# Early loads for attention, a reordered first image, and the experts' weight chain in another place

### What is the reference?

```python
# attention (324 rows of 192 in each image: 196 patches and 128 text rows)
h = concat([tokens(x), txt], axis=1)
latent = layernorm(h) @ basis_w.T                                 # rank 64
head_mats = core / 12 + (head_residual - mean(head_residual, 0))
scores = einsum('bnr,hrs,bms->bhnm', latent, head_mats, latent) / 8
v = layernorm(h) @ value_w.T + value_b
h = h + softmax(scores) @ v                                       # by head, 16 columns each
# experts
flat = layernorm(h).reshape(-1, 192)
probs = softmax(flat @ router_w.T)
topk_probs, topk_idx = top_k(probs, 2)
running = 1 + 0.1 * (probs.sum(0) - 1) + 0.01
balanced = topk_probs / running[topk_idx]
balanced = balanced / balanced.sum(-1)
outs = silu(flat @ w1[e].T) @ w2[e].T                             # e: the two picked experts
out = h + (outs * balanced).sum(over the two)
```

### What was edited?

Attention's small weights, and the first two images' rows, are loaded while the tokenizer runs: the weights before its stores start, the rows once its first batch is stored. The buffers for them live through both stages. The transposed weights go to `ps_t` in place of `ps_m`. Image 0's queries come before its values, two couples ahead of the scores; image 1's normalized rows, transposes and latents go between image 0's couples. The clearing of `q_lo` moves from VectorE to GpSimd, and the routing constants behind the third couple. In the experts' `middle`, VectorE's `goal` and `weigh` come ahead of `x_half` and `finish`.

```diff
@@ new class Attention_inputs; tokenize, sync @@
+    def load_weights(self, q):
+        _, basis_w, core, head_residual, value_w, value_b, router_w, _ = self.sources
+        q.dma_start(self.basis_raw[:, :], basis_w).then_inc(self.w_in, 16)
...
+    def load_rows(self, q, dst, i, p, landed):
+        txt, h_dram = self.sources[0], self.sources[-1]
+        q.dma_start(dst[0:PTILE, p, 0:2, :],
+                    h_dram[bass.ds(i, 1), 0:2 * PTILE, :].rearrange("a (t p) d -> p (a t) d", t=2)).then_inc(landed[p], 16)
+        q.dma_start(dst[:, p, 2, :], txt[bass.ds(i, 1), :, :].rearrange("a p d -> (a p) d")).then_inc(landed[p], 16)
...
+            following.load_weights(sp)
             for bi in range(BATCHES):
+                if bi == 1:
+                    for u in range(SLOTS):
+                        sp.wait_ge(tok_out[u], 16 * (GRID // SLOTS))
+                    sp.wait_ge(following.front_clear, 1)
+                    for i in range(2):
+                        following.load_rows(sp, following.h_front, i, i, following.front_in)
@@ tokenize, gpsimd @@
+            pool.memset(following.h_front[:, :, :, :], 0.0).then_inc(following.front_clear, 1)
@@ attention, sync prologue @@
-                sp.wait_ge(consts, 1)
-                load(h_front, 0, 0, front_in)
...
-                load(h_front, 1, 1, front_in)
-                sp.wait_ge(consts, 2)
+                sp.wait_ge(consts, 3)
                 for i in range(2):
-                    load(h_back, i, i, back_in)
+                    inputs.load_rows(sp, h_back, i, i, back_in)
@@ attention, gpsimd @@
-            pool.memset(h_front[:, :, :, :], 0.0).then_inc(consts, 1)
-            pool.memset(h_back[:, :, :, :], 0.0).then_inc(consts, 1)
             pool.memset(ident[:, :], 0.0).then_inc(const_step, 1)
             pool.memset(eps[:, :], LN_EPS).then_inc(consts, 1)
             pool.wait_ge(const_step, 1)
             pool.affine_select(out=ident[:, :], in_=ident[:, :], compare_op=ALU.not_equal, fill=1.0,
                                base=0, pattern=[[-1, 128]], channel_multiplier=1).then_inc(consts, 1)
+            pool.memset(h_back[:, :, :, :], 0.0).then_inc(consts, 1)
+            pool.wait_ge(consts, 3)
+            pool.memset(q_lo[RANK:128, :, :].bitcast(F32), 0.0).then_inc(order_in, 1)
+            pool.wait_ge(order_in, 1)
             pool.memset(values[:, :, :, :, :], 0.0).then_inc(const_step, 1)
             pool.wait_ge(const_step, 2)
@@ attention, scalar prologue @@
                 layernorm_scale(0)
+                transposed(0)
                 act.wait_ge(mat_step, 3)
                 act.activation(mats_hi[:, :, :], residual[:, :, :], ACT.Copy).then_inc(mat_step, 1)
+                latents(0, 0, ps_q)
+                query(0, 0)
                 layernorm_scale(1)
-                for i in range(2):
-                    transposed(i)
-                    latents(i, i, ps_q)
+                query(0, 1)
                 for k in range(COUPLES):
-                    query(0, k)
+                    if k + 2 < COUPLES:
+                        query(0, k + 2)
+                    if k == FIRST_TURN:
+                        transposed(1)
+                    if k == FIRST_LATENTS:
+                        latents(1, 1, ps_m[:, 1, :])
@@ attention, vector @@
-            dve.memset(lat_one[RANK:128, :, :].bitcast(F32), 0.0).then_inc(one_row, 1)
-            dve.memset(q_lo[RANK:128, :, :].bitcast(F32), 0.0).then_inc(one_row, 1)
-            dve.wait_ge(one_row, 1)
-            dve.memset(lat_one[RANK:RANK + 1, :, :].bitcast(F32), -1.0).then_inc(one_row, 1)
-            dve.memset(q_hi[:, :, FLAT:].bitcast(F32), 0.0).then_inc(one_row, 1)
@@ attention, vector prologue @@
                 dve.tensor_reduce(mean_mat[:, :], residual[:, :, :].rearrange("p h s -> p s h"), AX, ALU.add).then_inc(mat_step, 1)
+                for part in range(4):
+                    layernorm_refine(0, part)
+                for t in range(NTILES):
+                    layernorm(0, 0, t)
+                dve.wait_ge(w_turned, 1)
+                dve.tensor_copy(basisT[:, :, :, :], ps_t[0:HALF, 0:2 * RANK].rearrange("p (k a r) -> p k a r", k=2, a=1)
+                                .to_broadcast([HALF, 2, 2, RANK])).then_inc(w_ready, 1)
                 dve.wait_ge(mat_step, 1)
                 dve.tensor_tensor(mean_mat[:, :], core_sb[:, :], mean_mat[:, :], ALU.subtract).then_inc(mat_step, 1)
                 dve.wait_ge(mat_step, 2)
                 dve.scalar_tensor_tensor(out=residual[:, :, :],
                                          in0=mean_mat[:, :].rearrange("p (a s) -> p a s", a=1).to_broadcast([128, HEADS, RANK]),
                                          scalar=1.0 / HEADS, in1=residual[:, :, :], op0=ALU.mult, op1=ALU.add).then_inc(mat_step, 1)
-                for part in range(4):
-                    layernorm_refine(0, part)
-                for t in range(NTILES):
-                    layernorm(0, 0, t)
-                dve.wait_ge(w_turned, 1)
-                dve.tensor_copy(basisT[:, :, :, :], ps_m[0:HALF, 0, 0:2 * RANK].rearrange("p (k a r) -> p k a r", k=2, a=1)
-                                .to_broadcast([HALF, 2, 2, RANK])).then_inc(w_ready, 1)
-                dve.tensor_copy(routerT[:, :, :], ps_m[0:HALF, 0, 256:256 + 2 * EXPERTS].rearrange("p (k e) -> p k e", k=2)).then_inc(w_ready, 1)
-                dve.tensor_copy(valueT[:, :, :], ps_m[0:HALF, 1, 0:2 * DIM].rearrange("p (k o) -> p k o", k=2)).then_inc(w_ready, 1)
-                layernorm_stats(1, 1)
-                layernorm_moments(1)
+                dve.tensor_copy(routerT[:, :, :], ps_t[0:HALF, 256:256 + 2 * EXPERTS].rearrange("p (k e) -> p k e", k=2)).then_inc(w_ready, 1)
+                dve.tensor_copy(valueT[:, :, :], ps_t[0:HALF, BANK:BANK + 2 * DIM].rearrange("p (k o) -> p k o", k=2)).then_inc(w_ready, 1)
                 dve.wait_ge(mat_step, 4)
                 dve.tensor_tensor(mats_lo[:, :, :], residual[:, :, :], mats_hi[:, :, :].bitcast(F32),
                                   ALU.subtract).then_inc(mat_step, 1)
+                latents(0, 0, ps_q)
+                dve.wait_ge(order_in, 1)
+                query(0, 0, 0)
+                layernorm_stats(1, 1)
+                layernorm_moments(1)
+                query(0, 0, 1)
+                dve.memset(lat_one[RANK:128, :, :].bitcast(F32), 0.0).then_inc(one_row, 1)
+                dve.wait_ge(one_row, 1)
+                dve.memset(lat_one[RANK:RANK + 1, :, :].bitcast(F32), -1.0).then_inc(one_row, 1)
+                dve.memset(q_hi[:, :, FLAT:].bitcast(F32), 0.0).then_inc(one_row, 1)
+                dve.wait_ge(consts, 4)
+                for part in range(2):
+                    value(0, 0, part)
                 for part in range(4):
                     layernorm_refine(1, part)
-                for t in range(NTILES):
-                    layernorm(1, 1, t)
-                latents(0, 0, ps_q)
-                dve.wait_ge(consts, 5)
-                for part in range(2):
-                    value(0, 0, part)
-                latents(1, 1, ps_q)
-                dve.wait_ge(one_row, 4)
-                dve.wait_ge(order_in, 6)
+                done = 0
+                for k in range(COUPLES):
+                    if k + 2 < COUPLES:
+                        query(0, 0, k + 2)
+                    while done < PAIRS and PAIR_COUPLE[done] <= k:
+                        maximum(0, 0, done, FIRST_BANKS[done % 2])
+                        done += 1
+                    if k == FIRST_TURN - 1:
+                        for t in range(NTILES):
+                            layernorm(1, 1, t)
+                    if k == FIRST_LATENTS:
+                        latents(1, 1, ps_m[:, 1, :])
+                        first_places()
+            def first_places():
+                dve.wait_ge(one_row, 3)
...
-                query(0, 0, 0)
-                done = 0
-                for k in range(COUPLES):
-                    if k + 1 < COUPLES:
-                        query(0, 0, k + 1)
-                    while done < PAIRS and PAIR_COUPLE[done] <= k:
-                        maximum(0, 0, done, FIRST_BANKS[done % 2])
-                        done += 1
@@ attention, tensor @@
-            pe.wait_ge(consts, 5)
+            pe.wait_ge(consts, 2)
...
             mm.then_inc(w_turned, 1)
-            pe.wait_ge(w_ready, 3)
@@ attention, tensor prologue @@
                 transpose_x(0)
+                pe.wait_ge(w_ready, 1)
                 latents(0, ps_q)
+                pe.wait_ge(mat_step, 5)
+                query(0, 0, 0)
+                query(0, 0, 1)
+                pe.wait_ge(w_ready, 3)
                 for c in (2, 0, 1):
                     value(0, c)
-                pe.wait_ge(v_ready, 2)
-                transpose_x(1)
-                pe.wait_ge(lat_lo, 1)
-                latents(1, ps_q)
-                pe.wait_ge(lat_lo, 2)
-                pe.wait_ge(mat_step, 5)
```

(118 more changed lines are left out.)

5 lines of the change are left out of this document (removed).

### What did one profiled run look like?

The page is one execution under the profiler, slowest core; times in us unless marked ns, Lnnn a source line. Parts: engine busy times, 40 slices in busy tenths (PEclk is TensorE's granted clock), DMA queues, the critical chain, the costliest instruction groups (busy, mean ns, idle before and its releaser), DMA issues. The chain is left out here.

```text
span 1253.7 us, 27685 instructions
## 1 busy us (share of the span) xinstructions
PE 1016.7 (81%) x7372; PEld 843.1 (67%) x7373; DVE 795.2 (63%) x2600; ACT 602.2 (48%) x1249; POOL 372.3 (30%) x561
## 2 busy tenths in 40 slices
PE   1668884678999999999999999616888888888881
PEld 1668883457777777877777777515777777777770
DVE  4569997445677767777677776409555555555560
ACT  0057882135565555555565655405344444444440
POOL 2122211000023232333333333542233333333341
PEclk9988997578999999999999999957799999999996
DMA  8460002236444444444444443116233333333324
GB/s 195 80 174 24 19 19 69 48 83 178 100 101 105 111 120 104 113 108 117 108 118 102 108 99 100 57 33 177 34 53 52 52 52 51 52 51 51 51 29 140
DMA packets 107900, 107.92 MB, mean 86 GB/s; under 512 B 17280, under 2 KB 100628, under 8 KB 107760
## 3 DMA queue, kind: packets, MB, share of 16 engines
q1 hardware_dynamic: 87932, 85.31, 27.1%
q0 software_dynamic: 17664, 17.83, 9.3%
q10 hardware_dynamic: 2228, 3.93, 1.3%
HBM read 41.93 MB, written 28.90 MB: 56 GB/s over the span
## 5 line engine op out<-in xcount | busy, mean ns | idle before, releaser
L1191 DVE TENSOR_REDUCE row_max<-ps_s 128x2 f32<-128x648 f32 x248 | 201.3, 812 | 108.3 <-PE ps_s L1489 106.4
L1037 ACT ACTIVATE probs<-ps_t 108x512 f32<-108x512 f32 (+1 forms) x384 | 201.2, 575 | 58.9 <-PE ps_t L1515 52.3
L1888 POOL DMA_INDIRECT sum<-result,goal_int x88 | 137.0, 1557 | 241.5 <-DVE goal_int L2042 163.5
L1514 PE MATMUL ps_t<-q_lo,lat_one 128*108 128x324 f32 (+2 forms) x768 | 196.2, 293 | 2.7 <-DMA q_lo<-max_rows 1.9
L1515 PE MATMUL ps_t<-q_hi,lat_t 128*108 128x324 f32 (+2 forms) x768 | 187.7, 286 | 0.0
L1489 PE MATMUL ps_s<-lat_q,q_hi 128*128 128x324 f32 x481 | 134.1, 358 | 30.4 <-DMA q_hi<-q_couple 14.9
L2190 PE MATMUL ps_y<-w_both,hT_hi 128*128 x352 | 115.1, 382 | 38.1 <-DVE hT_lo L2046 38.1
L1514 PEld LDWEIGHTS ps_t<-q_lo,lat_one 128*108 128x108 f32 x768 | 134.5, 175 | 6.4 <-issue 3.9
L1515 PEld LDWEIGHTS ps_t<-q_hi,lat_t 128*108 128x108 f32 x768 | 134.7, 175 | 1.4
L954 POOL TENSOR_TENSOR h_back<-h_back,scaled 128x192 f32<-128x192 f32 x48 | 28.6, 597 | 359.0 <-DVE scaled L1208 235.9
L1489 PEld LDWEIGHTS ps_s<-lat_q,q_hi 128*128 128x128 f32 x481 | 78.3, 193 | 79.2 <-issue 32.6
(11 more groups left out here) (281 smaller groups left out, 2328.2 us busy)
## 6 DMA issues: line engine op xcount, KB each, us to landing
q_hi<-q_couple SPq DMA_DIRECT2D x384, 81.0 KB
lines<-in_x SPq DMA_DIRECT2D x8, 1176.0 KB
rows<-rows_by_expert SPq DMA_DIRECT2D x88, 100.5 KB, 2.3
q_lo<-q_lo SPq DMA_DIRECT2D x96, 81.0 KB
w_raw<-in_L_ffn_w SPq DMA_DIRECT2D x1, 3072.0 KB, 12.8
w_raw<-in_L_ffn_w SPq DMA_DIRECT2D x2, 1536.0 KB, 13.7
h<-tok SPq DMA_DIRECT2D x28, 84.0 KB
h_front<-h SPq DMA_DIRECT2D x16, 147.0 KB
```

The costliest lines, as they stand in the source:

```text
L1037: act.activation(probs[:, slot, a:b], ps_t[0:KEYS, a:b], ACT.Exp, scale=SCORE_SCALE).then_inc(probs_ready, 1)
L1191: dve.tensor_reduce(row_max[:, p, 2 * j:2 * j + chunks], src[:, :].rearrange("p (c m) -> p c m", c=2)[:, 0:chunks, 0:N], AX, ALU.max).then ...
L1514: pe.matmul(ps_t[0:KEYS, a:b], lat_one[:, p, keys], q_lo[:, p, queries], start=True, stop=False)
L1888: pool.indirect_dma_start(sum_dram[:, :], bass.IndirectOffsetOnAxis(goal_int[:, u, :], 0), result[:, u, :], None, compute_op=ALU.add).then ...
```

### What were the times without the change?

| | before |
|---|---|
| time, median of 3 (lowest to highest) | 1251.4 us (1250.47 to 1255.82) |
| profiled execution: time, span | 1255.39 us, 1253.7 us |
| mean granted TensorE clock | 0.925 of full speed |
| TensorE matmul busy | 1016.7 us (81%) |
| VectorE busy | 795.2 us (63%) |
| ScalarE busy | 602.2 us (48%) |
| GpSimd busy | 372.3 us (30%) |

### What was predicted before the run?

The prediction took attention's serial opening and TensorE's waits for hT_lo in the experts' stage as limits, with stores bounding the latter's gain. Sum: 1251.4 - 17 + 1 - 30 = 1205 us, range 1191 to 1224.

### Did it help?

The edit saved 3.0% of the run time.

The changed kernel takes 1215.8 us (median of 4 runs, 1213.57 to 1219.53) against 1253.6 us of the kernel before, timed beside it (1250.47 to 1258.18). The ratio is 0.970, with a 95% interval of 0.9655 to 0.9742: the change takes off 3.0%, some 38 us.

A forecast was written before the change was run, and what follows sets the result against it.

The forecast's parts named there:

- main cause: Experts' stage: TensorE waits 38.1 us in 88 blocks for hT_lo; with VectorE's chain behind h_half, 30 us go.
- the discount from 37 to 30 us: Experts' blocks: up to 37 us could go, but stores, 3.55 us each with the wait for their predecessor, bound it: 30.
- would lose nothing: Experts' blocks: x_half behind the chain starts at about 1005.6, when x_hi ends anyway, 0.8 us before the first layer's read.
- The danger named: Experts' blocks: the early goal waits for a store and holds x_half; 35 us lost, kernel near 1270; slower 0.03.
- Attention's opening: Attention's start: first query some 19 us earlier, of which some comes back in the couples' chain; 17 us expected.
- the forecast 19: Attention's opening: the first query product starts near 216 us instead of at 235.33, some 19 us earlier.
- the reason given for the 9.9: Attention's opening: statistics start at 213.78 us because rows and weights are fetched late; with them there, near 204.
- the way from the statistics on: Attention's opening: the same steps still take 6.4 us to the transposes and 5.9 to the latents.
- Queries two ahead add little: Attention's opening: issuing queries two couples ahead of the scores adds little; no separate size given.
- The loads in the tokenizer: Tokenizer: the loads moved into it should cost about 1 us.
- the 1251.4 that the sum began from: Whole kernel: the time in us before the change from which the forecast's terms were counted.

### Why was the prediction nearly right, and where it missed?

Forecast were 1205 us, within 1191 to 1224; measured were 1215.8. Direction and main cause were right, and the gain was 38 us where 46 were forecast.

**The main cause: the experts' blocks, forecast -30 us, measured -30.3.** In 87 of the 88 blocks TensorE waited for hT_lo, the low part of its second layer's input, ahead of that layer, since VectorE, which makes it (h_half), was still at the goal and weight chain, the target rows and weights of another block, when ScalarE's half was done. With that chain behind h_half the wait fell from 38.1 to 3.9 us and the stage from 340.6 to 310.3. The kernel before with that one reordering alone took 0.9767 of its time (29.2 us less), with blocks of 310.4 us in all. With only the target rows moved, and the weights' chain left where it was, the kernel gained 3 us and the wait stayed at 33.5.

**The reason given for the discount from 37 to 30 us was wrong.** It was put down to the stores, which wait for their predecessors to land. They do wait longer now (109.5 us in place of 72.1 over the 88 blocks), but on GpSimd, where it costs nothing: TensorE is busy for 301.4 of the 310.3 us. That the 30 came out was luck. The difference is plain accounting: 3.9 of the 38.1 us are two waits that no order takes away, as they stand in the changed kernel too, and 3.7 us of idle time for "issue" came in their place before the same product.

**That x_half, which makes the low part of the first layer's input (x_lo) and now stands behind the chain, would lose nothing was right.** In a block from the middle of the stage the chain ends when the high part does, and x_lo is ready 0.45 us before the first layer that reads it; TensorE's idle time before that layer is 4.1 us in the whole stage, and was 2.7. The danger named, a goal that waits for a store and holds x_half behind it, didn't come: VectorE was never idle before the goal.

**Attention's opening was forecast at -17 us and measured at -15.5, by terms that were off in both directions.** The first statistics came 9.9 us earlier in the stage and the order ahead of the first query gave 9.1, together the forecast 19. But the reason given for the 9.9, that rows and weights were fetched only once the stage began, is not what held the statistics: image 0's rows had landed 3.8 us into the stage, and VectorE was at its clearings (6.67 us for q_lo alone) until 10.0. With the rows loaded early and the clearings left in front, the statistics would have come no earlier, by that trace; it was not tried alone. That the change moved both made the number come out, which was luck. The size was missed at the next step, that the way from the statistics on takes 6.4 us to the transposes and 5.9 to the latents as before: it took 11.3 and 5.7. The clearing of q_lo had gone from VectorE to GpSimd, and while it ran for 6.71 us it held a VectorE instruction on 3 columns for 5.44 us in place of 0.17. A second memset held the normalized rows for 1.7 us. With half of the clearing left out the hold fell to 2.07 us, and the first query came 3.4 us earlier. The -15.5 is of one pair of traces: three traces with the old opening took 62.8 to 63.9 us for it, two with the new one 48.1 and 49.7.

**"Queries two ahead add little" was not borne out by the traces.** With them one ahead, the opening took 51.6 us, against 48.1 and 49.7 in the two traces with two ahead: 1.9 to 3.5 us. The times don't separate the two. The work that went from ahead of the first query to between the couples (image 0's values, image 1's rows and latents, the routing constants) isn't free there: with the queries one ahead, the stretch from the first query to the exponentials took 34.4 us with that work in it and 32.1 to 32.9 without, so it cost 1.5 to 2.3 us, far less than the 9 us that it took ahead of the first query.

**The loads in the tokenizer were forecast at +1 us, and came to +3.7.** Their bytes were thought of, and not their place. Eight issues, 4.8 us of SyncE's time, stood in front of the first store of tokens, and the whole stage runs behind that store: in seven traces it ends 111.2 to 111.7 us after it. Three traces without the early loads end the stage at 201.8 to 203.8 us, three with them at 206.9 to 208.9. With the loads issued some 19 us earlier the stage ended 2.4 us earlier.

The rest of the miss: 2.9 us in the remainder of attention, which no part of the change is meant for and which spread by 5.6 us over the traces, and 2.2 because the kernel before took 1253.6 us beside this one and not the 1251.4 that the sum began from.

### What carries over to other kernels?

In a software-pipelined loop look at what the engine that feeds the bottleneck does in front of its instruction. Eight tiny instructions that TensorE had no need of yet cost 0.4 us in each of 88 blocks, and putting them behind the one that is waited for was three quarters of this gain. Loads moved into an earlier stage are free only if their issue is: count 0.6 us each on the queue, and ask what stands behind them there. Before loads are moved at all, look at the engine that reads them: if it had no idle time before the read, as VectorE here, its own earlier instructions hold it and not the load, and these have to move as well. And a job that is handed to an idle engine can still hold the busy one, so look at the durations of the busy engine's instructions after it, not only at their waits.

### What did the runs show of the hardware?

- **A memset on GpSimd holds some VectorE instructions for as long as it lasts, and others not at all.** During the 6.71 us clearing a TENSOR_TENSOR (0.16 us), a SCALAR_TENSOR_TENSOR (0.16) and a TENSOR_REDUCE (1.45 where it took 1.41) ran as ever; a TENSOR_SCALAR from SBUF to SBUF of 128x3 elements took 5.44 us. The profile books this as the instruction's own duration, and not as idle time. The Trainium skill, in "SBUF — State Buffer", section "Who interferes with whom", has it that copies, casts and tensor_scalar in a 2-port mode need the pair of ports that VectorE shares with GpSimd, and that the later one is blocked in full while tensor_reduce never is. The trace agrees, and so does the run with half of the clearing (3.33 us of memset, 2.07 of the instruction).
- **The issue of an indirect DMA on GpSimd holds a VectorE copy too, but only in a part of it.** In the experts' blocks the copy of 128x8 elements behind the goal took 163 ns in the mean before the change and 297 after. In the changed kernel's trace 47 of the 88 copies start 0.52 to 0.84 us after the start of one of GpSimd's 1.56 us issues, and each of them ends 1.03 to 1.04 us after that start, so that they take 511 ns down to 195. The others, inside an issue and outside, take 158 to 175 ns, but for one of 224. Before the change none started in that part, though 38 overlapped the beginning of an issue. It costs nothing here: TensorE's idle time before the first layer, which waits for what VectorE does next, is 4.1 us in the whole stage. By the same section of the Trainium skill this would be the same pair of ports, as it has GpSimd's making of descriptors need their write side, which it calls inferred; no run here separates that from something else.
- **A DMA issue isn't a fixed price.** The same load of basis_raw took SyncE 0.54 us at 91 us and 6.52 us at 72 us, behind four loads of 1176 KB and two of their neighbour rows.
